# First-layer expert weights copied inside SBUF by VectorE, and other step lists, in a four-layer metaformer with a mixture of experts

**Trace summary.** The page is one execution under the profiler, slowest core; times in us unless marked ns, Lnnn a source line. Parts: engine busy times, 40 slices in busy tenths (PEclk is TensorE's granted clock), DMA queues, the critical chain, the costliest instruction groups (busy, mean ns, idle before and its releaser), DMA issues.

```text
span 724.9 us, 20600 instructions
## 1 busy us (share of the span) xinstructions
PE 498.3 (69%) x8574; PEld 405.7 (56%) x8574; DVE 496.4 (68%) x1438; ACT 283.8 (39%) x436; POOL 250.3 (35%) x197
## 2 busy tenths in 40 slices
PE   0688487668757667777496768766766718949992
PEld 0375375547636545665375547635644617939992
DVE  6869747968896678798847988896478645301312
ACT  0454532364347234543633265346323205312330
POOL 6423401530351032422500532352033262675452
PEclk9979579778996895899789868996896578988997
DMA  3000008100000100000001000000000134546663
GB/s 117 1 2 2 1 3 268 52 2 16 1 2 2 32 1 3 2 16 1 2 4 30 3 1 16 3 2 2 2 2 3 58 111 131 159 140 215 202 186 106
DMA packets 22719, 34.50 MB, mean 48 GB/s; under 512 B 3266, under 2 KB 12612, under 8 KB 22564
## 3 DMA queue, kind: packets, MB, share of 16 engines
q1 hardware_dynamic: 20132, 28.00, 12.9%
q0 software_dynamic: 2496, 5.18, 2.0%
HBM read 26.95 MB, written 9.33 MB: 50 GB/s over the span
## 4 chain that ended last, share of the span: by engine, by line
DVE 38%; PE 29%; issue 16%; POOL 8%; DMA 5%; ACT 4%; SPq 1%; POOLq 0%; DVEq 0%; ACTq 0%
PE turn L623 6%; PE score L703 6%; PE small L733 5%; DVE rope L941 5%; DVE rope L951 5%; DVE stats L857 5%; POOL dispatched L500 4%; PE score L823 4%; DVE prob L972 3%; PE score L678 3%; DVE top L970 3%; PE small L835 3%; POOL rstd L461 3%; DVE x_nrm L905 2%; DVE x_res L922 2%
## 5 line engine op out<-in xcount | busy, mean ns | idle before, releaser
L461 POOL TENSOR_TENSOR rstd<-veps,mhalf 128x8 f32<-128x8 f32 x28 | 46.5, 1660 | 247.3 <-DVE veps L880 247.0
L703 PE MATMUL score<-kE,qT 32*32 32x64 f32 (+1 forms) x3072 | 71.1, 298 | 62.1 <-POOL kR L472 28.1
L703 PEld LDWEIGHTS score<-kE,qT 32*32 32x32 f32 (+1 forms) x3072 | 60.8, 144 | 75.2 <-issue 49.2
L573 ACT ACTIVATE probT<-turn 128x512 f32<-128x512 f32 x96 | 54.1, 596 | 104.1 <-PE turn L623 103.8
L472 POOL TENSOR_TENSOR kR<-rope,rope 128x512 f32<-128x512 f32 x32 | 43.8, 1368 | 117.5 <-DVE rope L941 117.5
L970 DVE TENSOR_REDUCE top<-score 128x16 f32<-128x1024 f32 (+1 forms) x48 | 58.5, 1218 | 35.9 <-PE score L703 35.9
L1097 DVE TENSOR_SCALAR y_sb<-small,gate 128x128 f32<-128x128 f32 x46 | 15.8, 350 | 76.4 <-PE small L835 76.4
L623 PE MATMUL turn<-ident,prob 128*128 128x128 f32 x384 | 67.7, 334 | 0.2
L823 PE MATMUL score<-xT,w_now 128*128 128x128 f32 x368 | 52.2, 289 | 13.9 <-DMA w_now<-in_w 13.0
L972 DVE TENSOR_TENSOR prob<-score,top 128x1024 f32<-128x1024 f32 x48 | 58.8, 1224 | 1.6
L509 POOL DMA_INDIRECT answers<-y_sb,home x46 | 44.3, 963 | 45.1 <-DVE y_sb L1097 40.0
(11 more groups left out here) (113 smaller groups left out, 938.5 us busy)
## 6 DMA issues: line engine op xcount, KB each, us to landing
w_now<-in_w SPq DMA_DIRECT2D x46, 256.0 KB, 2.8
dispatched<-in_slots_init SPq DMA_DIRECT2D x2, 1518.0 KB, 9.4
slots<-dispatched SPq DMA_DIRECT2D x6, 396.0 KB, 4.5
w_all<-in_w SPq DMA_DIRECT2D x1, 2048.0 KB, 17.2
pairs<-answers SPq DMA_DIRECT2D x8, 256.0 KB, 3.9
ws<-in_w_s SPq DMA_DIRECT2D x4, 257.0 KB, 2.6
wt<-in_w_t SPq DMA_DIRECT2D x4, 257.0 KB, 2.7
x_in<-in_x SPq DMA_DIRECT2D x2, 512.0 KB, 4.3
```

Of the source, the lines that this page charges most:

```text
L461: nc.gpsimd.tensor_tensor(rstd[:, q.nth % 4, :], veps[:, q.nth % 4, :], mhalf[:, :], ALU.pow).then_inc(rstd_ready, 1)
L573: nc.scalar.activation(probT[:, q.nth % 2, 2 * k:2 * k + 2, 2 * h:2 * h + 2, :].rearrange("p k g n -> p k (g n)"), turn[:, u % 2, :].rearr ...
L703: last = nc.tensor.matmul(score[b * n:(b + 1) * n, g, c * 2 * n:(c + 1) * 2 * n], qT[rows, tok:tok + n], kE[rows, :, tok:tok + n], start=q ...
```

**Timings so far.**

| | us |
|---|---|
| time of the kernel, median of 3 runs (lowest, highest) | 731.89 (728.98, 733.98) |
| time of the profiled execution | 726.68 |
| its span, first to last instruction | 724.9 |
| busy: PE 498.3, DVE 496.4, ACT 283.8, POOL 250.3 | |

**Task.**

```python
for i in range(4):
    xs = layernorm(x);  x_s = attention(xs, w_qkv_s[i], w_out_s[i])        # 32 sequences of 64
    xt = layernorm(x + x_s);  x_t = attention(xt, w_qkv_t[i], w_out_t[i])  # 128 sequences of 16
    x = layernorm(x_s + x_t) + x
# mixture of experts, E=8, F=512, top 2
probs = softmax(xf @ Wr);  w, idx = top_k(probs, 2)
for w1, w2, g in zip(W1, W2, gates.T):
    acc += g[:, None] * (gelu(xf @ w1) @ w2)
```

**Modification.** The first expert matrices of all experts are loaded once, early in the kernel, to `w1_all`. DVE copies the one of each block to a ring of two buffers (`copy_first`, one copy in each tick, two ahead of the first), after reading the block's expert number into a register. SP loads no more weights: it issues `fetch(0)`, `fetch(1)`, `settle(0)`, `settle(1)` in that order. The eight sends of a half are single steps, so that POOL's two inverse roots for half 1 (`stats.f10`, `stats.e10`) stand after the sixth and the eighth send of half 0 instead of after all of them. The first send of half 1 stands ahead of tick 1, the other seven ahead of tick 3. Half 1's route (`turn`, `logits`, `rank`, `place`) moves from ticks 2 to 7 to ticks 0 to 2, and both merges stand after the last tick. The step lists of the layers are reordered in a few places.

```diff
-WAYS, ANSWERS = 6, 12
+WAYS, ANSWERS = 2, 12
 ORDERS, "PE":
-        score.s00 head.t10- mix.t10- score.s01 out.t10- head.s00 mix.s00 head.s01 mix.s01 out.s00 turn.s10
-        project.s10 values.s10 turn.t00 project.t00 values.t00 score.s10 score.s11 head.s10 mix.s10 head.s11
+        head.t10- score.s00 mix.t10- score.s01 out.t10- head.s00 mix.s00 head.s01 mix.s01 out.s00 turn.s10
+        project.s10 turn.t00 project.t00 values.s10 values.t00 score.s10 head.s10 score.s11 mix.s10 head.s11
         score.t00 mix.s11 out.s10 head.t00 mix.t00 turn.t10 project.t10 out.t00 score.t10 values.t10 turn.s00+
 "DVE":
-        soft.s11 rest.s11 divide.s10 soft.t00 divide.s11 rest.t00 out.s10 stats.t10 normal.t10 divide.t00
-        divide.t01 project.t10 out.t00 stats.f00 final.f00 stats.s00+ stats.e00 normal.e00 soft.t10 normal.s00+
+        soft.s11 rest.s11 divide.s10 soft.t00 rest.t00 divide.s11 out.s10 stats.t10 normal.t10 divide.t00
+        divide.t01 project.t10 out.t00 stats.f00 final.f00 stats.e00 normal.e00 stats.s00+ soft.t10 normal.s00+
 "ACT":
-        head.t10- soft.s00 mix.t10- out.t10- rest.s00 head.s00 soft.s01 mix.s00 head.s01 rest.s01 mix.s01
-        out.s00 turn.s10 turn.t00 values.s10 part.s10 part.t00 values.t00 soft.s10 rest.s10 head.s10 soft.s11
-        mix.s10 head.s11 rest.s11 mix.s11 soft.t00 out.s10 rest.t00 head.t00 mix.t00 turn.t10 out.t00 part.t10
-        values.t10 turn.e00 turn.s00+ soft.t10 values.s00+ part.s00+ rest.t10
+        head.t10- mix.t10- out.t10- soft.s00 rest.s00 head.s00 mix.s00 soft.s01 head.s01 rest.s01 mix.s01
+        out.s00 turn.s10 turn.t00 part.s10 values.s10 values.t00 soft.s10 part.t00 head.s10 rest.s10 mix.s10
+        soft.s11 head.s11 rest.s11 mix.s11 soft.t00 rest.t00 out.s10 head.t00 mix.t00 turn.t10 out.t00 part.t10
+        turn.s00+ values.t10 turn.e00 soft.t10 values.s00+ part.s00+ rest.t10
 "POOL":
-        bias.s00 stats.f10- bias.s10 stats.s10 stats.t00 project.s10 project.t00 bias.f00 stats.t10 project.t10
-        bias.f10 stats.f00 stats.e00 stats.s00+ project.s00+
+        bias.s00 stats.f10- stats.s10 stats.t00 project.s10 project.t00 bias.f00 bias.s10 bias.f10 stats.t10
+        project.t10 stats.f00 stats.s00+ project.s00+ stats.e00
 TAIL, "PE":
-        logits.e00@0 head.t10@0 place.e00@0 mix.t10@0 out.t10@0 turn.e10@2 logits.e10@2 place.e10@7
+        logits.e00@0 place.e00@0 head.t10@0 mix.t10@0 out.t10@0 turn.e10@0 logits.e10@1 place.e10@2
 "DVE":
-        rank.e00@0 place.e00@0 divide.t10@0 divide.t11@0 out.t10@0 stats.f10@0 final.f10@0 stats.e10@0 normal.e10@0
-        origin.e00@0 rank.e10@3 place.e10@7 origin.e10@21 merge.e00@32 merge.e10@47
+        rank.e00@0 place.e00@0 divide.t10@0 divide.t11@0 out.t10@0 stats.f10@0 final.f10@0 stats.e10@0
+        normal.e10@0 origin.e00@0 rank.e10@1 place.e10@2 origin.e10@20 merge.e00@47 merge.e10@47
 "ACT":
-        rank.e00@0 head.t10@0 mix.t10@0 out.t10@0 turn.e10@2 rank.e10@3
+        rank.e00@0 head.t10@0 mix.t10@0 out.t10@0 turn.e10@0 rank.e10@1
 "POOL":
-        send.e00@0 stats.f10@0 stats.e10@0 send.e10@7
+        send.e00@0 send.e01@0 send.e02@0 send.e03@0 send.e04@0 send.e05@0 stats.f10@0 send.e06@0 send.e07@0
+        stats.e10@0 send.e10@0 send.e11@3 send.e12@3 send.e13@3 send.e14@3 send.e15@3 send.e16@3 send.e17@3
 SP, first layer:
+                    sp.dma_start(w1_all[:, :, :], w1.rearrange("e d f -> d e f")).then_inc(w_loaded, 16)
 SP, expert part:
-            for i in range(NBLK):
...
-                if i >= WAYS:
-                    sp.wait_ge(h_full, i - WAYS + 1)
-                e = sp.value_load(expert_of[0:1, h, b:b + 1], min_val=0, max_val=EXPERTS - 1)
-                sp.dma_start(w1_now[:, i % WAYS, :], w1[bass.ds(e, 1), :, :].rearrange("o d f -> d (o f)")).then_inc(w1_in[i % WAYS], 16)
-                if i == WAYS - 1:
-                    fetch(0)
-                if i == BLOCKS + 12:
-                    settle(0)
+            fetch(0)
+            fetch(1)
+            settle(0)
             settle(1)
 PE, tick:
-                        pe.wait_ge(w1_in[i % WAYS], 16 * (i // WAYS + 1))
+                        pe.wait_ge(w1_ready, i + 1)
 DVE:
+            def copy_first(i):
+                h, b = i // BLOCKS, i % BLOCKS
+                if i >= WAYS:
+                    dve.wait_ge(h_full, i - WAYS + 1)
+                if b == 0:
+                    dve.wait_ge(experts_known, h + 1)
+                e = dve.value_load(expert_of[0:1, h, b:b + 1], min_val=0, max_val=EXPERTS - 1)
+                nc.vector.tensor_copy(w1_now[:, i % WAYS, :],
+                                      w1_all[:, bass.ds(e, 1), :].rearrange("p o n -> p (o n)")).then_inc(w1_ready, 1)
 DVE, end of place, half 0:
+                        dve.wait_ge(w_loaded, 16 * 2)
+                        copy_first(0)
+                        copy_first(1)
 DVE, tick:
+                    if 0 < i < NBLK - 1:
+                        copy_first(i + 1)
```

More of the change, by code:

```diff
@@ L162, in tail_steps @@
         key = key_of(word, last)
-        placed[int(tick)] += [key[:4] + (c,) for c in range(HC)] if key[0] == "send" else [key]
+        placed[int(tick)].append(key)
     return [key for i in range(TICKS + 1) for key in placed[i] + [("tick", last, E, 0, i)][:TICKS - i]]
@@ L267, in metaformer @@
         y_sb = at("y_sb", [P, ANSWERS, P], 17664)
+        w1_now = at("w1_now", [P, WAYS, FF], 40832)
         xT = at("xT", [P, 2, XGROUP * P], 53760)
@@ L276, in metaformer @@
         oT = xnT
-        w1_now = sb("w1_now", [P, WAYS, FF])
+        w1_all = sb("w1_all", [P, EXPERTS, FF])
         w2_all = sb("w2_all", [P, EXPERTS, FF])
@@ L361, in metaformer @@
         h_ready = sem("h_ready")
-        w1_in = [sem(f"w1_in{i}") for i in range(WAYS)]
+        w1_ready = sem("w1_ready")
         answered = [sem(f"answered{i}") for i in range(ANSWERS)]
@@ L807, in _ @@
                     if i == 0:
-                        pe.wait_ge(w_loaded, 16)
+                        pe.wait_ge(w_loaded, 16 * 2)
                         pe.wait_ge(score_free, 2 * q.scores)
@@ L1076, in _ @@
                     link(nc.vector.tensor_scalar(code_of[:, q.half, :], picked[:, 0, :], -1.0, float(EXPERTS), ALU.mult, ALU.add))
+                    if q.half == 0:
+                        dve.wait_ge(w_loaded, 16 * 2)
+                        copy_first(0)
+                        copy_first(1)
                 elif q.step == "origin":
```

**Forecast.** Layers were bound by a chain through DVE and PE, longest on DVE; PE paced the expert part. Expert part 16.0 - 8.4 - 1.5 - 0.85 = 5.2 us plus layers 7.8 gave 13.0: 731.9 to 718.9, range 710 to 729.

**After the run.** New time over old: 0.9856, so faster.

| | before | after |
|---|---|---|
| time of the kernel, median, same chip | 731.58 | 721.29 (719.89 to 723.74) |
| ratio with its 95% interval | | 0.9856 (0.9815 to 0.9896) |
| time of the profiled execution; its span | 726.68; 724.9 | 720.79; 719.0 |
| slot numbers of half 0 known (end of the layers) | 572.92 | 573.32 |
| from there to the end of the span ("the stage") | 152.0 | 145.7 |

The change brings 10.3 us; 13.0 were predicted. The profiled execution of before lies 5 us under its median, that of after only 0.5, so the two spans differ by just 5.9. In these two executions all of that lies in the expert part: the layers end within 0.4 us of each other. In the listing of after the first expert product is L812, the second L824, the copy L858, a result `y_sb` L1105, sends L489, answers L498, and the inverse root on POOL L450.

What follows compares the result with a forecast made beforehand.

Steps and rivals of the forecast that it cites:

- Stalls, 16.0: Expert part: resident weights remove PE's waits at block 18 and behind settle(0) and the cold start, 16.0 us gained.
- The early route, 8.4: Start of the blocks: half 1's rank and place on DVE delay block 6 from 618.47 to 626.9, 8.4 us lost.
- Blocks stop while they run: First blocks: with in-order engines, blocks stop during rank ahead of tick 1 and place ahead of tick 2; block 3 at 618.6.
- Copies, 1.5 per 43 ticks: Steady ticks: DVE's register load and 0.6 us copy lengthen the chain, 1.5 us lost over 43 ticks, bounds 0 and 5.
- Rivals on the shared port: Ticks: copies and POOL's DMAs block each other, in part (11 us lost, 728.4, chance 0.11) or fully (26 us, 743.4, 0.05).
- The layers, 7.8: Layers: reordered step lists gain 7.8 us in sum, bounds 2 and 11; a layer takes 134.5 to 135 us, not 137.
- bias.f10 ahead of stats.t10 ... hidden, just: POOL in the layers: bias.f10 delays stats.t10 by 0.6 us, hidden by DVE's later wait of 0.77; cost 0.
- Term (a), 4.2: Layers 1 to 3: head.t10- ahead of score.s00 fills PE's wait for keys, 1.4 us a layer, 4.2 gained.
- Term (b), 3.6: Four layers: head.s10 ahead of score.s11 fills PE's wait for DVE, net 0.9 us a layer, 3.6 gained.
- the lists bring nothing: Layers: a delayed exponential or bias eats what the moved transposes gain; 726.7 us, chance 0.14.
- The end, 0.85: After the last tick: both merges follow it, so SP is late by 0.85 us; the other 12.90 us stay.
- The rival in which PE goes on through `place` and stays warm: First blocks: the route costs less, block 6 starts at 621; time near 712 us, chance 0.08.

Runs made afterwards that it cites:

- the second measurement of after: The changed kernel, unedited, measured once more in a later group; 721.77 us, ratio 0.9890.
- all but the lists: The changed kernel with the old step lists of the layers (ORDERS of before); 721.93 us, ratio 0.9887.
- no copies: The changed kernel with PE reading the matrix of expert i mod 8 straight from the resident table, output not the reference's; 716.59 us, ratio 0.9833.
- four buffers: The changed kernel with four copy buffers filled early, 13 answer buffers and bias.f10 behind stats.t10 again; 711.24 us, ratio 0.9740.
- the route late and two buffers: The changed kernel with half 1's route and all its sends at the ticks of the kernel before; 730.17 us, ratio 1.0017.
- the bias step: The changed kernel with POOL's bias.f10 behind stats.t10 and project.t10 again; alone 717.90 us, ratio 0.9829.

**Why the prediction was right or wrong.**

The direction, the range and the main term were right; 13.0 us came out as 10.3. In the expert part the two profiled executions can be set against each other from the slot numbers on:

- Block 0 starts 31.25 us after them, not 27.86: 3.4 lost.
- From there to block 6 it is 21.73 us, not 17.69: 4.0 lost.
- From block 6 to the last `y_sb` it is 79.18 us, not 93.55: 14.4 gained.
- From there to the end it is 13.5 us, not 12.9: 0.6 lost.

Sum 6.3 us (7.3 in the second measurement of after, 8.3 by the ratio of all but the lists), and 5.2 were predicted.

**Stalls, 16.0.** Right in size: 14.4, and the missing 1.8 us have a place. PE waits 0.68 and 0.56 us at 649.78 and 652.39 for a copy that stands behind a `y_sb`, and that waits 2.06 and 1.43 us for its buffer. At 657.24 it waits 0.58 us for a copy that stands behind the five small operations of `origin.e10`, a term that the prediction hasn't got:

```profile
655.68 0.19 DVE L1092 SCALAR_TENSOR_TENSOR home<-slots,picked 128x23 int32<-128x23 f32 x1
656.76 0.43 DVE L858 COPY w_now<-w_all 128x512 f32 x1 [0.89 <-issue]
```

```profile
657.24 1.16 PE L812 MATMUL score<-xT,w_now 128*128 128x128 f32 x8 [0.58 <-DVE w_now L858]
```

So "PE has no wait at block 18" failed by 0.68 us. The prediction looked at answer 2 alone ("leaves POOL only at 638.9 and lands by 642: hidden by 3 us"). Timeline of POOL and of SP's queue in after, and the landing of the answers:

```profile
618.79 1.03 POOL L489 DMA_INDIRECT dispatched<-routed,slot_idx  x1 [19.31 <-DVE slot_idx L1068]
...
641.96 0.96 POOL L498 DMA_INDIRECT answers<-y_sb,home  x1 [0.31 <-issue]
643.23 0.96 POOL L498 DMA_INDIRECT answers<-y_sb,home  x1 [0.30 <-issue]
```

```profile
642.99 2.46 SPq L419 DMA_DIRECT2D slots<-dispatched  x4
```

```profile
DMA to landing us min/median/max: 2.2/2.2/6.6
```

Answer 2 left at 641.96, because the slot numbers came 1.8 us later than reckoned and the first send another 0.9 behind them. It landed 2.3 us later, at 644.2, one microsecond before block 14 took its buffer at 645.24. The late ones are its followers. Answer 3 left at 643.23 and landed after 5.1 us, at 648.4, which is when block 15's `y_sb` could start; answer 4 landed after 6.6 us, at 651.05, for block 16. The median landing is 2.2 us. The slow ones coincide with half 1's table, which SP requested at 642.99; no run takes the table away to show that it is the cause. A slack of 3 us that rests on sixteen DMAs in a row and on a quick landing is no slack.

**The early route, 8.4.** The size was right and the reason was wrong in part. Block 6 starts at 626.30, 626.9 was predicted. But of the 4.0 us in blocks 0 to 6, 3.2 are the copies' (no copies: 18.51), and only 0.8 the route's place. The rest of the loss, 3.4 us ahead of block 0, was 2 in the prediction. Sends took up to 1.45 us and half 0's table was requested at 598.77, where before it was 595.37. "Blocks stop while they run" holds ahead of block 2, with and without copies: blocks 0, 1 and 2 are 5.1 and 5.8 us apart in the kernel without copies too, since PE's own list has `logits.e10` and `place.e10` between them, and PE idles 1.39 us there for the last operation of `rank`. (In after PE idles 1.58 and 1.32 us before block 3; twice some 3 us were predicted.) It does not hold for `place` by itself: block 3 follows 1.78 us behind block 2 without copies, 4.86 with two buffers. That step failed. There DVE holds PE up only because the copy for the next block stands in its queue behind `place`; with four buffers 1.1 us of that is left, at block 5, and with the route late and two buffers it is worse. The prediction had the copies in its list of times but costed them only per tick, with no term for their place in DVE's queue.

**Copies, 1.5 per 43 ticks.** Nothing per tick, the lower bound. The operation is 0.43 us instead of 0.6, and it starts 0.39 us after the result's end instead of 0.8, so the register load runs in part beside the result, as in the chain of 1.6 us.

**Rivals on the shared port.** Neither the 11 nor the 26 us are there. Ticks are 1.79 us, answers take 961 ns in the mean and sends 1016, which were 963 and 964 before. Small effects are there: the second send of half 0, beside the first copies, takes 1.18 us, and 0.96 before and in the kernel without copies. The Trainium skill ("SBUF — State Buffer", "Who interferes with whom") says that a VectorE operation in a two-port mode and a GpSimd one shut each other out for a whole instruction. The trace agrees at the 0.83 us above, and the copy of 512 elements in the 0.43 us of a two-operand one of 256 fits with a faster mode. The same page ("A bandwidth-pool intuition that's wrong") has a GpSimd DMA go from about 620 to about 3100 ns beside a VectorE copy; no run here shows anything of that size.

**The layers, 7.8.** Here the prediction failed: 2.5 us. By its own sign it was wrong here, "if layers keep their 137 us": from one out.s10 to the next it is 136.7 to 138.4 us in before and 136.4 to 139.3 in the two executions of after, not 134.5 to 135. "bias.f10 ahead of stats.t10 ... hidden, just" was the wrong term, priced at 0 and costing 2 to 4.5. The delay of 0.6 us was sized right in layer 2 (some 0.65), the hiding was wrong: the wait of 0.77 us stays 0.73. Term (a), 4.2, is between 0 and 3. It took freed idle time of PE and of DVE's next wait as gained, while 0.71 of DVE's 1.14 us stay. Term (b), 3.6, has that size against the other new steps (3.5 to 4.0) and isn't shown against the old list. The rival "the lists bring nothing" (726.7) was named with the right mechanism, a bias that eats the gain. That the total is near 13 nonetheless is in part luck, two errors of opposite sign: layers 5 us too high, expert part 1 to 3 us too low.

**The end, 0.85,** measured 0.64: right. The rival in which PE goes on through `place` and stays warm (712) did not occur either. Four buffers bring the first half of it, PE going on through `place`; their 711.24 contains the bias step as well.

**What to carry to other kernels.**

When a load on a DMA queue is replaced by a copy on a compute engine, don't ask only what a copy costs in a steady tick: look at the longest step in that engine's order, and give the ring enough buffers to run through it, filled ahead. Here two more buffers and two early copies won back 2.1 of the 3.2 us that the copies cost in the first blocks. A wait hides a delay only if what it waits for does not move with the delayed step: look at what ends the wait before calling a step hidden.

**What the runs showed of the hardware.**

- An operation of 128x8 on DVE, 0.17 us alone, took 0.83 us while POOL added 128x1024 in SBUF.
- An indirect DMA's time on POOL is mostly 0.95 to 0.96 us even beside the copies. In after, 8 of the 32 sends took 1.03 to 1.45 us, five of them in half 0; before, all sends but the first took 0.95 to 0.96. Those of 1.16, 1.15 and 1.45 are there without copies too, that of 1.18 is not. The slowest copy took 0.61 us.
- An answer landed in 2.2 us in the median of after and in 6.6 at most; before, with the weight loads on the queues, the median was 3.4 and the most 5.2.
- Layers of the same instructions ended between 571 and 577 us; the whole gain that was forecast for them is 7.8. The granted clock from 270 to 407 was 0.79 in the profiled execution of after and 0.84 in its second one; the eight products of 512 columns that start at 285.47 took 6.72 us in the one and 5.31 in the other.
